# Engine loops written out as straight programs, with every wait for a constant value

## The diff under test

Each `Fori` becomes a loop of Python that writes the bodies one after the other. The order of the operations on each engine, their sizes and what they wait for are the same; the loop register, its branch and the arithmetic on it are gone, and every wait asks for a constant. The tests such as `isinstance(b, int) and b == 0` give the same answer, since a loop index is never 0 where it matters. Nine places are changed:

```diff
@@ prepare, stages (PE, ACT, DVE)
-            with eng.Fori(1, B // 2 - 1) as bp:
+            for bp in range(1, B // 2 - 1):
                 pair(bp)
...
@@ layer_0 (POOL)
-            with pool.Fori(0, NQ) as cq:
+            for cq in range(0, NQ):
...
@@ layer_0 (ACT; PE alike)
-            with act.Fori(1, NQ) as cq:
+            for cq in range(1, NQ):
                 sweep(cq, False)
...
@@ layer_0 (DVE)
-            with dve.Fori(2, NQ) as cq:
+            for cq in range(2, NQ):
...
@@ layer_1 (POOL)
-            with pool.Fori(1, B) as b:
+            for b in range(1, B):
                 rstd(b)
...
@@ layer_1 (PE; ACT and DVE alike)
-            with pe.Fori(1, B // 2 - 1) as bp:
+            for bp in range(1, B // 2 - 1):
                 body(2 * bp, 0, False)
                 body(2 * bp + 1, 1, False)
...
```

More of the change, by code:

```diff
@@ L425, in _ @@
             sweep(0, True)
-            with pe.Fori(1, NQ) as cq:
+            for cq in range(1, NQ):
                 sweep(cq, False)
@@ L755, in _ @@
             body(1, 1, False)
-            with act.Fori(1, B // 2 - 1) as bp:
+            for bp in range(1, B // 2 - 1):
                 body(2 * bp, 0, False)
@@ L855, in _ @@
             body(1, 1, False)
-            with dve.Fori(1, B // 2 - 1) as bp:
+            for bp in range(1, B // 2 - 1):
                 body(2 * bp, 0, False)
```

## The computation

```python
x = _layernorm(x + _L0_gnn_ref(x, W, a, adj))   # mask^T @ h, scores, leaky relu
x = _layernorm(x + _L1_gnn_ref(x, adj))         # softmax(mask(x x^T / 8)) @ x
x = _layernorm(x + _L2_gnn_ref(x, adj, W, a))   # softmax(mask(leaky(s_i + s_j))) @ (x W)
x = _layernorm(x + _L3_gnn_ref(x, adj, W, a))   # the same form, then elu
```

## The kernel as it stood

| what | before |
|---|---|
| time, median of 3 runs | 1681.3 us |
| the profiled execution: its span | 1675.9 us |
| PE busy | 1456.7 us (87%) |
| DVE busy | 1265.2 us (75%) |
| ACT busy | 1053.3 us (63%) |
| POOL busy | 265.6 us (16%) |
| instructions in the profile | 49239 |
| instruction queues q8 and q14 | 2.65 MB and 0.26 MB |
| start of the store of a batch's row for batch g+2, made in the body of batch g, layer 3, batches 0 to 5 | 1268.22, 1323.69, 1379.22, 1435.09, 1491.08, 1545.40 us |
| ScalarE copies of transposed x in `prepare`, two steps apart, straight code | 20.02, 23.06, 26.10, 29.14 us |
| the same in the loop | 46.99, 50.06, 53.13 us |

### Its profile

One profiled execution on the slowest core, in us unless ns is written; L12 is line 12 of the kernel. 1 busy time (PEld: TensorE's weight loads), 2 busy tenths in 40 slices (PEclk: granted clock), 3 DMA queues, 4 the chain that ended last, 5 costly groups with the idle time before them and its releaser, 6 DMA issues.

```text
span 1675.9 us, 49239 instructions
## 1 busy us (share of the span) xinstructions
PE 1456.7 (87%) x21124; PEld 1033.7 (62%) x21124; DVE 1265.2 (75%) x1675; ACT 1053.3 (63%) x1301; POOL 265.6 (16%) x254
## 2 busy tenths in 40 slices
PE   4799948999999999994389988999999988899894
PEld 4444423333333333332389988899989988888893
DVE  6649875676876876875469887889887887788784
ACT  6422216666666666653478777879777876687681
POOL 0005440000000000001102212122212211221111
PEclk6699978999999999996599999999999999999997
DMA  9123000000000000000100111100111101110001
GB/s 232 58 94 121 29 0 1 1 1 1 1 1 0 0 0 1 1 1 1 51 14 17 28 28 28 28 15 17 29 28 28 39 17 28 41 40 15 28 15 26
DMA packets 80090, 46.27 MB, mean 28 GB/s; under 512 B 69276, under 2 KB 69532, under 8 KB 77720
## 3 DMA queue, kind: packets, MB, share of 16 engines
q1 hardware_dynamic: 78984, 42.08, 9.4%
q10 hardware_dynamic: 912, 1.28, 0.3%
HBM read 39.03 MB, written 4.33 MB: 26 GB/s over the span
## 4 chain that ended last, share of the span: by engine, by line
issue 20%; PE 19%; POOL 5%; DVE 4%; ACT 4%; POOLq 0%; DVEq 0%; ACTq 0%
PE banks L1102 11%; PE banks L1106 7%; ACT z L1202 3%; POOL bias L1013 2%; DVE mp L1375 2%; POOL st L1042 1%; PE banks L1112 1%; DVE vf L1302 1%; POOL st L1038 1%; PE banks L1065 0%; POOL tops L1016 0%; ACT uv L1176 0%; PE banks L1077 0%; POOL tt L1031 0%; ACT v L1162 0%
## 5 line engine op out<-in xcount | busy, mean ns | idle before, releaser
L1102 PE MATMUL banks<-v,mp 128*128 128x130 f16 (+1 forms) x8192 | 706.6, 215 | 86.4 <-DVE mn L1383 38.3
L1102 PEld LDWEIGHTS banks<-v,mp 128*128 128x128 bf16 x8192 | 530.7, 98 | 93.5 <-DVE mn L1383 39.6
L1106 PE MATMUL banks<-v,mask_t 128*128 128x65 f16 x6144 | 566.1, 195 | 10.6 <-issue 10.2
L1106 PEld LDWEIGHTS banks<-v,mask_t 128*128 128x128 bf16 x6144 | 485.4, 98 | 15.1 <-issue 14.7
L1202 ACT ACTIVATE z<-si,bias 128x2048 bf16<-128x2048 f32 x240 | 472.4, 1993 | 0.0
L836 DVE TENSOR_TENSOR pm<-e,mask_t 128x1024 f32<-128x1024 f32 x256 | 302.4, 1223 | 127.3 <-ACT e L733 124.3
L733 ACT ACTIVATE e<-banks 128x1024 f32<-128x1024 f32 x256 | 248.6, 1022 | 178.1 <-PE banks L655 177.9
L1375 DVE TENSOR_TENSOR mp<-z,mask_t 128x2048 bf16<-128x2048 bf16 x240 | 292.7, 1222 | 43.2 <-ACT z L1202 25.3
L603 PE MATMUL banks<-pm,xv 128*64 128x512 f32 x1024 | 247.5, 605 | 0.0
L655 PE MATMUL banks<-xa 128*128 128x512 f16 x512 | 196.2, 383 | 1.7 <-ACT xb L706 1.3
L655 PE MATMUL banks<-xb,xa 128*128 128x512 f16 x512 | 195.3, 381 | 0.0
(11 more groups left out here) (174 smaller groups left out, 1711.2 us busy)
## 6 DMA issues: line engine op xcount, KB each, us to landing
si<-s_i_rows SPq DMA_DIRECT2D x16, 1024.0 KB, 5.1
stage<-in_adj SPq DMA_DIRECT2D x12, 1024.0 KB, 5.2
x_rows<-in_x SPq DMA_DIRECT2D x8, 512.0 KB, 5.3
out_x<-x_rows SPq DMA_DIRECT2D x8, 512.0 KB, 4.5
stage<-in_adj SPq DMA_DIRECT2D x4, 768.0 KB, 4.6
a<-in_a ACTq DMA_DIRECT2D x1, 1024.0 KB, 5.7
stage<-in_adj SPq DMA_DIRECT2D x4, 224.0 KB, 4.7
s_i_rows<-h SPq DMA_DIRECT2D x16, 8.0 KB
```

The source lines that it names most:

```text
L1102: nc.tensor.matmul(acc[:, 0:lead.shape[1]], a, lead, start=(jt == 0 and half == 0 and it % 3 == 0), stop=False, skip_group_check=True)
L1106: mm = nc.tensor.matmul(acc[:, W1:2 * W1], m, w[:, 4 + half, :], start=False, stop=False, skip_group_check=True)
```

## Expected

Layer 1 was taken as hidden by TensorE's large matmuls, layer 2 as bound by small matmuls, layer 3 by another chain. Gains 1 + 1 + 0 + 5 + 0.5, some 7 us, took 1681.3 to 1674 us, between 1665 and 1683.

## On the chip

Change in run time: -0.74%.

| | before | after |
|---|---|---|
| median | 1681.68 us (6 runs, 1677.45 to 1685.84) | 1669.14 us (6 runs, 1664.82 to 1674.10) |
| ratio | | 0.9926, 95% interval 0.9902 to 0.9951 |
| span of the profiled execution | 1675.9 us | 1672.3 us |
| instructions in the profile | 49239 | 47338 |
| instruction queues q8 and q14 | 2.65 and 0.26 MB | 2.72 and 0.30 MB |

What follows compares the result with a forecast made beforehand.

Steps and rivals of the forecast that it cites:

- Layer 1: Layer 1's loops: straight body 64.03 us, looped 63.96 us each; TensorE's large matmuls hide the loop's cost, so gain 0.
- `prepare`: Preparing stage: two steps take 3.04 us straight and 3.07 us looped; with loop entry and branch, gain about 1 us.
- Layer 0: Layer 0: two branches between sweeps on TensorE, estimated to cost 1 us together.
- Layer 2: Layer 2, bound by small matmuls: looped bodies 50.5 us, straight 49.4 us; loop costs 4.4 us, entered as 5.
- Near the branch: Layer 2's branch: TensorE stands 6.2 us waiting only for its own issue, part of which slack absorbs.
- Layer 3: Layer 3: straight body 55.47 us, looped 54.3 to 56.0 us; paced by another chain, gain 0 to 1 us.
- The way to the other side: Layers 2 and 3: shifted TensorE fetches add 1 us in each of 8 bodies, about 1684 us; chance of slower 0.10.

## Looking back

### Why the prediction was right, and where it missed

The forecast was 1674 us between 1665 and 1683, some 7 us less than before, and 0.55 for faster by over 0.3%; measured were 1669.14 us, 12.5 us less than before. The main cause: each of the two loops of layers 2 and 3 makes TensorE branch back once, and the code at the target comes late. The first matmul behind the branch waited 3.30 us in layer 2 and 5.89 us in layer 3, for nothing but its own issue, where the other borders between batches show 0.57 to 1.20 us; in straight code the two borders show 1.30 and 1.23 us. TensorE's waits on issue from 830 to 1640 us fall from 34.5 to 25.3 us, by as much as the two borders had (9.2 us). On another chip, writing out all loops of layers 2 and 3 alone gave a ratio of 0.9927 (0.9903 to 0.9951), the whole of what the change gave on the first; writing out TensorE's loop alone in these layers gave 0.9948 (0.9928 to 0.9968), and the stalls of 4.80 to 8.31 us that its branches had there went with it. That the code comes late is read from the DMA records of before: a block of 16384 bytes of TensorE's instructions starts 0.2 and 2.8 us after the last matmul before the two branches, and the first matmul behind follows its arrival by 1.7 and 1.9 us. The Trainium skill says of a taken branch that execution goes on only when the target has been fetched ("Runtime: NRT & Kernel Launch", section "Instruction fetch mechanics"), and these rows agree. Beside this main cause, the first two stages gave 3.9 us in the profiled pair.

Point by point:

- Layer 1 was to gain nothing. Right, though the two intervals compared were not straight against looped code. The one of 64.03 us, from 376.42 to 440.45 us, lies almost wholly in batch 2, which is the first looped body, and GpSimd's own loop covers batches 1 to 7. By TensorE's first matmul of each body (line 655) the looped bodies before take 63.94 to 63.98 us, with the branch among them, and the straight bodies 1 and 6 take 63.93. That its long matmuls, 4 us a step, are what leaves time to fetch across the branch was not tested.
- `prepare` was to gain 1 us. Right: 1.2 us.
- Layer 0 was to gain 1 us for its two branches, an estimate with no row behind it. Mis-sized: it gave 2.65 us, 1.51 us of it at one of them. With the first two stages alone written out the kernel was faster by a ratio of 0.9962 (0.9943 to 0.9980) on another chip.
- Layer 2 was to gain 5 us, worked out from what looped bodies take over straight ones (50.5 against 49.4 us each). Bodies 2 to 5 gave 2.1 us together in the profiled pair (201.98 to 199.92 us) and 5.0 us on another, slower chip (211.50 with the loops of layers 2 and 3 kept, in an execution that was the longest of twelve, and 206.48 with them written out), so the size is met on one chip and is less than half on the other. The reading spread the cost over four bodies, as if the loop's arithmetic slowed each. It sits in one place. On the slower chip the body behind the branch fell from 57.91 to 51.09 us when the loops were written out, and looped bodies with no branch before them were as short as straight ones (50.65 and 50.85 against 50.70 and 51.05 us). On the first chip the body behind the branch fell from 51.83 to 47.74 us.
- "Near the branch TensorE stands 6.2 us with nothing to wait for but its own issue": only the 3.30 us of it are the branch. The others, 2.09 us the longest, come before the branch, while the store of line 981 is landing, and straight bodies have stalls of that sort as well (up to 2.0 us after).
- Layer 3 was given 0 to 1 us, because its looped bodies take no longer than its straight one and another chain paces it. This is the step that failed. Its looped bodies gave 3.0 us together in the profiled pair (221.71 to 218.68 us) and 7.5 us on the slower chip (232.46 to 225.01). An average over bodies that have slack hid a stall of 5.89 us, which the list of TensorE's waits of the kernel before already has as its longest. The body behind it fell from 55.99 to 54.04 us in the profiled pair, and on the slower chip from 62.39 to 56.78 us. How much of a stall slack takes up varies: with TensorE's loop kept and the other engines' written out, a stall of 7.00 us there left the body at 57.91 us.
- The way to the other side was straight code whose fetches fall worse, 1 us in each of eight bodies, ending at about 1684 us. The sum is off: 8 us on top of 1674 is 1682. Straight code that got slower is in the trace, though it did not win. The start of layer 2 with its first body, straight in both kernels, takes 61.81 us before and 65.89 us after. It grew by 3.6 us as well when the whole program was written out with the store changed (60.32 to 63.88 us), and was 62.0 to 63.4 us in the four kernels with a part written out. 3.1 us of the 4.1 are there before TensorE's first matmul of that body, as much as GpSimd stands longer on issue around its first all-reduce (12.39 and 7.39 us before, 13.07 and 9.77 us after). Why is open. So the part that came true is on GpSimd and not on TensorE, whose waits on issue fell.

What stays open in the sum: the profiled pair accounts for 3.9 us in the first two stages and 5.1 us in the looped bodies of layers 2 and 3, with 5.6 us lost in their straight bodies; the difference of the medians, 12.5 us, needs some 8 to 9 us net from layers 2 and 3. The profiled executions were the shortest of six before and the longest of six after, and no trace shows the median pair. On the slower chip the gains of the two parts add up to some 19 us, where the whole change gave 12.5 us on the first; the whole was not run there. Also open is by what way VectorE, ScalarE and GpSimd gave a ratio of 0.9974 (0.9957 to 0.9992) when only they were written out in layers 2 and 3, or whether that is more than the 2 us, 0.9988, that the interval also holds.

The stall behind a branch is no fixed price. In five of the six stalls looked at, on two chips, the block of instructions starts 2.0 to 3.1 us after the last matmul, while the store of 2048 single values is landing or the 1 MB load that waits for it is under way; in the sixth neither is, and it starts after 0.2 us. With the loops kept, but with a store that moves 64 bytes from each partition in one piece in place of 2048 single values of 4 bytes (other values come back, the operations stay), the kernel took 1641.36 us against 1703.08 us before on the same chip. From the last matmul to the first behind the branch it was then 2.68 us in layer 2 and 3.29 us in layer 3, 0.3 and 2.1 us more than at the neighbouring borders, where TensorE waits for ScalarE. Writing out every loop then gave 2.5 us more.

### What to carry to other kernels

Price a loop by its branches, first on the engine that issues the most instructions (TensorE here), and look for the first instruction behind each: where it waits on issue, straight code gains about that less the slack of the next body (with stalls of 3.30 and 5.89 us gone, the bodies behind them were 4.1 and 2.0 us shorter); in layer 1, with its long matmuls, it gained nothing. Ask also which transfers are under way at the branch, since the blocks of instructions stand among the DMA packets of the trace: here they came late while one store of small packets was landing, or the load that waits for it was under way. Changing that store was worth 62 us where writing out the loops was worth 12.5. An average over bodies is no price for an event that happens in one of them.

### What was not expected of the hardware

A store of 8 KB in 2048 packets of 4 bytes cost this kernel 62 us more over its 16 issues than one of 64 bytes from each partition, 3.9 us each on average. In the bodies of layer 2 nearly all of its packets are recorded within 3 us of issue, in layer 3 most within 5, but it takes far longer to land: the load that waits for it follows it by 11.2 us (1015.28 to 1026.47 us), and by 1.5 us with the store in one piece (1005.86 to 1007.32 us). SyncE's waits for the store, from 800 to 1640 us, before and then with the store in one piece:

```profile
SPq L986 <- DMA s_i_rows<-h: 129.8, 12, 12.4
```

```profile
SPq L986 <- DMA s_i_rows<-h: 25.9, 14, 3.7
```

The cost shows in engines that have nothing to do with the store. No wait of TensorE in layers 2 and 3 is named issue any more, in the looped or in the straight program. The waits of the looped kernel with the store in one piece, PE from 830 to 1640 us, begin with

```profile
PE banks L1102 <- ACT uv L1176: 28.9, 15, 3.3
PE banks L1102 <- DVE mp L1375: 12.8, 11, 2.0
PE banks L1102 <- DVE mn L1383: 12.6, 14, 2.2
```

where the same list before begins with

```profile
PE banks L1102 <- issue: 23.3, 21, 5.9
```

All waits of that list add up to 69.9 us before and 54.3 us with the store in one piece, on different chips, so part of what stood as issue came back as waits for ScalarE. The trace of before also lacks some of the semaphore signals (it has 223 of the 256 that tell of the store's landings), so that a wait named issue may have had another end. Most of these waits, apart from the two behind the branches, end with no block of instructions having come in the 2 us before; by what way the store causes them is not shown. Part of the 62 us lies at the start of layer 2: from the last power of layer 1 to TensorE's first matmul of layer 2 it is 38.6 us with the store in one piece and 45.8 us before. GpSimd stood 143.7 us on issue ahead of its 16 all-reduces (line 1016) before and 94.9 us with the store in one piece; the first of them waited 12.39 us in place of 5.67. The runs also scatter less: 1699.87 to 1708.20 us in nine runs of the kernel before, 1640.05 to 1643.31 us in five of the looped kernel with the new store, on one chip. The Trainium skill, "DMA: Bandwidth & Descriptors", section "Rules for kernel authors", says that a strided last dimension lowers to one descriptor per element, and the 2048 small packets of each store agree with it. Its section "Queues, rings and completion order" says that each DMA engine takes turns between queues and changes only at the end of a packet, which it gives as typically some 9 to 17 descriptors. The load shows as 128 pieces of 8 KB, an estimated eight for each of the 16 DMA engines, so one turn could hold all of an engine's share; the blocks of instructions that began only as the load's last piece ended (1037.29 after 1037.28 us, and 1040.44 us for both) are in keeping with it, and no run here shows more.

The granted clock of TensorE over the first 84 us was 0.65 before, a mean between its levels of 1.2 and 2.4 GHz, and 1.00 after, the higher level. It is no part of the gain there: straight code of two steps of `prepare` takes 3.04 us in either, and the kernel with the first two stages alone written out had 0.67 and reached layer 1 as early (239.88 against 240.37 us).
